# The residual's bias moved to GpSimd, token numbers written ahead, and pair loads held behind the stores

### What is the reference?

```python
h = edge(x)                                   # (8, 256, 256)
h = h + attention(layernorm(h))               # 16 heads of 16 rows
n = layernorm(h)
p = softmax(n @ Wg.T); top2 -> weights, normalised by (sum + 1e-9)
for e in range(8):
    a, b = split(n @ W1[e].T + b1[e])
    out += ((a * sigmoid(b)) @ Wo.T + bo) * comb[..., e]
return h + out
```

### Which lines change?

The bias leaves VectorE altogether: the residuals of all images are stored without it, and GpSimd adds `bo*wsum` to all 16 tiles, half a tile at a time in two operations, eight tiles between the stores of expert tiles 22 to 36 and eight behind the last store. The token numbers are written into the rows as soon as the buffer is free, and not right before the scatter. The last stage's pair loads wait: two go out when the real tiles' stores have landed, the other 14 when every store has landed, those of padding too. On VectorE in the expert stage the low part of the rows comes ahead of the row numbers, and the bias offsets are read ahead.

```diff
@@ SyncE
-            if s - 3 in range(IMAGES - 4):
+            if live(s - 3):
                 sp.wait_ge(S["h2_made"], 2 * (s - 2))
                 store_residual(s - 3)
-            if s >= IMAGES:
-                sp.wait_ge(S["res_made"], 2 * (s - IMAGES + 1))
-                store_residual(s - 4)
-        sp.wait_ge(S["res_made"], 8)
-        store_residual(IMAGES - 1)
         for t in range(TILES):
-            if t == LAST // (TOP * H):
+            if t == 2:
+                for p in range(2):
+                    sp.wait_ge(e_stored[p], 16 * ((MAX_TILES + 1 - p) // 2))
                 sp.wait_ge(S["e_a_done"], MAX_TILES)
@@ GpSimd
         def scatter(u):
-            nonlocal steps
-            pool.wait_ge(S["xn2_made"], u + 1)
-            pool.tensor_copy(xn2[u % NX][:, :, D + 1], cst[:, C_TOKEN + 2 * u:C_TOKEN + 2 * u + 2]).then_inc(S["pool_step"], 1)
-            steps += 1
-            pool.wait_ge(S["pool_step"], steps)
+            pool.wait_ge(S["tokens_set"], u + 1)
             pool.wait_ge(S["places_made"], u + 1)
+        def set_tokens(u):
+            if u >= NX:
+                pool.wait_ge(scattered[u % NX], 64 * (u // NX))
+            pool.tensor_copy(xn2[u % NX][:, :, D + 1], cst[:, C_TOKEN + 2 * u:C_TOKEN + 2 * u + 2]).then_inc(S["tokens_set"], 1)
...
+        def c_bias(t):
+            for half in range(2):
+                if t or half:
+                    pool.wait_ge(S["c_biased"], 2 * t + half)
+                pool.tensor_scalar(bias_part, bo_all[:, half * P:(half + 1) * P], wsum[:, t:t + 1], None, ALU.mult)\
+                    .then_inc(S["c_bias_part"], 1)
+                pool.wait_ge(S["c_bias_part"], 2 * t + half + 1)
+                row = res_in[:, t * D + half * P:t * D + (half + 1) * P]
+                pool.tensor_tensor(row, row, bias_part, ALU.add).then_inc(S["c_biased"], 1)
         for j in range(MAX_TILES):
...
+            if j == MAX_TILES - 1 - TILES:
+                pool.wait_ge(S["wsum_made"], IMAGES)
+                pool.wait_ge(S["small_in"], 80)
+                pool.wait_ge(S["c_res"], 16 * TILES // 2)
+            if j >= MAX_TILES - 1 - TILES and (MAX_TILES - 1 - j) % 2 == 0 and j < MAX_TILES - 1:
+                c_bias((j - (MAX_TILES - 1 - TILES)) // 2)
+        pool.wait_ge(S["c_res_late"], 16 * TILES // 2)
+        for t in range(TILES // 2, TILES):
+            c_bias(t)
@@ VectorE
-        def add_bias(u):
-            dve.wait_ge(S["wsum_made"], u + 1)
-            dve.wait_ge(S["small_in"], 80)
-            dve.wait_ge(S["xn2_made"], u + 1)
-            h = h_all[:, u % 4]
-            for t in range(2):
-                dve.scalar_tensor_tensor(h[:, t], bo_all[:, :], wsum[:, 2 * u + t:2 * u + t + 1], h[:, t], ALU.mult, ALU.add)\
-                   .then_inc(S["res_made"], 1)
-            if s == IMAGES:
-                add_bias(IMAGES - 4)
-                    if s < STEPS - 1:
-                        add_bias(s - 3)
-        add_bias(IMAGES - 1)
         def e_low(j, p):
+            at = ds(j, 1)
             dve.wait_ge(S["e_hi"], j + 1)
-            at = ds(j, 1)
+            dve.tensor_tensor(xT_e[:, p, 1], ps_et[p][:, 0:KD * P].rearrange("p (k n) -> p k n", k=KD),
+                              xT_e[:, p, 0].bitcast(F32), ALU.subtract).then_inc(S["e_split"], 1)
             dve.scalar_tensor_tensor(e_row[:, at], e_in[:, p, D:D + 1], tile_e[:, at], e_in[:, p, D + 1:D + 2],
                                      ALU.not_equal, ALU.add).then_inc(S["e_row_made"], 1)
-            dve.tensor_tensor(xT_e[:, p, 1], ps_et[p][:, 0:KD * P].rearrange("p (k n) -> p k n", k=KD),
-                              xT_e[:, p, 0].bitcast(F32), ALU.subtract).then_inc(S["e_split"], 1)
...
         def two_tiles(i):
+            off = [bias_at(2 * i + p) for p in range(2)]
             e_low(2 * i + 1, 1)
-            e_gate(2 * i, 0, 16 * i)
+            e_gate(2 * i, 0, off[0], 16 * i)
...
-        def c_bias(t):
-            row = res_in[:, ds(t * D, D)]
-            dve.scalar_tensor_tensor(row, bo_all[:, :], wsum[:, ds(t, 1)], row, ALU.mult, ALU.add).then_inc(S["c_biased"], 1)
...
         def c_result(t, b, turn, first=False):
             dve.wait_ge(S["c_y"], t + 1)
+            dve.wait_ge(S["c_biased"], 2 * t + 2)
...
-        dve.wait_ge(S["c_biased"], LATER)
-        dve.wait_ge(S["c_res_late"], 16 * TILES // 2)
```

More of the change, by code:

```diff
@@ L189, in _build @@
     ident = cst[:, C_ID:C_ID + P]
+    bias_part = cst[:, C_MASK:C_MASK + P]
     before = sb("before", [P, P], BF16)
@@ L256, in _build @@
         "s_done masked_made probs_made pT_done pT_made pv_done srec_made h2_made mv2_made rstd2_made xn2_made "
-        "xn2T_done xn2T_made gate_done gate_read logit_made gexp_made hits_made rank_done rank_read places_made "
-        "res_made wsum_made counts_made e_row_made count_done tables_made b1_in wo_in wo_hi wo_split w1_hi_made w1_lo_made "
+        "xn2T_done xn2T_made gate_done gate_read logit_made gexp_made hits_made rank_done rank_read places_made tokens_set "
+        "wsum_made counts_made e_row_made count_done tables_made b1_in wo_in wo_hi wo_split w1_hi_made w1_lo_made "
         "e_T e_hi e_split e_b_done e_a_done e_b_made e_sig_made e_a_read e_out_made "
-        "c_res c_res_late c_biased c_first c_sum c_T c_hi c_split c_y c_out dve_step pool_step").split()}
+        "c_res c_res_late c_biased c_bias_part c_first c_sum c_T c_hi c_split c_y c_out dve_step pool_step").split()}
     padded = [sem(f"padded{i}") for i in range(2)]
@@ L680, in _ @@
                 inverse_deviation(1, s - 2, "mv2_made", "rstd2_made")
+                set_tokens(s - 2)
             for c in SPLIT_AT[s]:
@@ L687, in _ @@
         inverse_deviation(1, u - 1, "mv2_made", "rstd2_made")
+        set_tokens(u - 1)
         split_low(CHUNKS - 4)
@@ L690, in _ @@
         inverse_deviation(1, u, "mv2_made", "rstd2_made")
+        set_tokens(u)
         split_low(CHUNKS - 3)
@@ L1004, in e_low, with e_gate @@
         def e_low(j, p):
+            at = ds(j, 1)
             dve.wait_ge(S["e_hi"], j + 1)
-            at = ds(j, 1)
+            dve.tensor_tensor(xT_e[:, p, 1], ps_et[p][:, 0:KD * P].rearrange("p (k n) -> p k n", k=KD),
+                              xT_e[:, p, 0].bitcast(F32), ALU.subtract).then_inc(S["e_split"], 1)
             dve.scalar_tensor_tensor(e_row[:, at], e_in[:, p, D:D + 1], tile_e[:, at], e_in[:, p, D + 1:D + 2],
                                      ALU.not_equal, ALU.add).then_inc(S["e_row_made"], 1)
-            dve.tensor_tensor(xT_e[:, p, 1], ps_et[p][:, 0:KD * P].rearrange("p (k n) -> p k n", k=KD),
-                              xT_e[:, p, 0].bitcast(F32), ALU.subtract).then_inc(S["e_split"], 1)
-        def e_gate(j, p, stored, first=False):
-            off = dve.value_load(tab_b[0:1, ds(j, 1)], min_val=0, max_val=(EXPERTS - 1) * 2 * H)
+        def e_gate(j, p, off, stored, first=False):
             dve.wait_ge(S["e_b_done"], j + 1)
@@ L1024, in e_gate, with bias_at @@
             dve.tensor_tensor(e_out[:, p], e_a[:, p], e_b[:, p], ALU.mult).then_inc(S["e_out_made"], 1)
+        def bias_at(j):
+            return dve.value_load(tab_b[0:1, ds(j, 1)], min_val=0, max_val=(EXPERTS - 1) * 2 * H)
+        off = [bias_at(j) for j in range(2)]
         e_low(0, 0)
         e_low(1, 1)
-        e_gate(0, 0, 0, True)
+        e_gate(0, 0, off[0], 0, True)
         e_low(2, 0)
-        e_gate(1, 1, 0, True)
+        e_gate(1, 1, off[1], 0, True)
         def two_tiles(i):
+            off = [bias_at(2 * i + p) for p in range(2)]
             e_low(2 * i + 1, 1)
-            e_gate(2 * i, 0, 16 * i)
+            e_gate(2 * i, 0, off[0], 16 * i)
             e_low(2 * i + 2, 0)
-            e_gate(2 * i + 1, 1, 16 * i)
-        def c_bias(t):
-            row = res_in[:, ds(t * D, D)]
-            dve.scalar_tensor_tensor(row, bo_all[:, :], wsum[:, ds(t, 1)], row, ALU.mult, ALU.add).then_inc(S["c_biased"], 1)
-        LATER = 2 * (IMAGES - 4)
-        FROM = MAX_TILES // 2 - 1 - LATER
-        with dve.Fori(1, FROM) as i:
-            two_tiles(i)
[L1047 to L1052, removed]
+            e_gate(2 * i + 1, 1, off[1], 16 * i)
+        with dve.Fori(1, MAX_TILES // 2 - 1) as i:
+            two_tiles(i)
         dve.wait_ge(S["wo_hi"], 1)
@@ L1056, in _ @@
         two_tiles(MAX_TILES // 2 - 1)
-        e_gate(MAX_TILES - 1, 0, 16 * (MAX_TILES // 2))
+        e_gate(MAX_TILES - 1, 0, bias_at(MAX_TILES - 1), 16 * (MAX_TILES // 2))
         def c_sum(t, b, loaded):
```

### Where does the old version spend its time?

The page is one execution under the profiler, slowest core; times in us unless marked ns, Lnnn a source line. Parts: engine busy times, 40 slices in busy tenths (PEclk is TensorE's granted clock), DMA queues, the critical chain, the costliest instruction groups (busy, mean ns, idle before and its releaser), DMA issues. The chain is left out here.

```text
span 326.7 us, 6523 instructions
## 1 busy us (share of the span) xinstructions
PE 270.1 (83%) x1507; PEld 228.9 (70%) x1508; DVE 234.7 (72%) x674; ACT 132.0 (40%) x271; POOL 144.1 (44%) x212
## 2 busy tenths in 40 slices
PE   0348999997999987440399999999999999749996
PEld 0326988986989976430278888787777777549996
DVE  4934476886778568565158888887888888747994
ACT  1332667644575473340222233233232333335671
POOL 0007469698788788778313233323233233310000
PEclk9995999999999999655579999999999999958999
DMA  6575375265433801799124444464443543699722
GB/s 196 172 266 195 123 242 160 73 210 169 151 125 95 313 17 65 235 390 305 57 91 134 161 161 134 156 224 142 150 161 120 170 141 117 205 410 385 273 76 69
DMA packets 32882, 57.49 MB, mean 176 GB/s; under 512 B 4766, under 2 KB 23982, under 8 KB 32622
## 3 DMA queue, kind: packets, MB, share of 16 engines
q1 hardware_dynamic: 24256, 39.76, 37.2%
q0 software_dynamic: 4656, 14.46, 11.7%
q10 hardware_dynamic: 3950, 3.04, 3.2%
HBM read 38.45 MB, written 20.63 MB: 181 GB/s over the span
## 5 line engine op out<-in xcount | busy, mean ns | idle before, releaser
L1249 PE MATMUL bank<-w_hi,xT 128*128 x312 | 108.4, 411 | 1.4 <-DVE xT L1009 1.4
L701 POOL DMA_INDIRECT by_token<-work x39 | 38.5, 986 | 94.3 <-DVE work L1007 85.6
L1249 PEld LDWEIGHTS bank<-w_hi,xT 128*128 128x128 f32 x312 | 59.7, 191 | 16.0 <-issue 3.0
L1249 PE MATMUL bank<-w_lo,xT 128*128 x156 | 62.7, 402 | 0.0
L570 ACT ACTIVATE e_b<-e_b 128x512 f32<-128x512 f32 x39 | 24.7, 632 | 86.1 <-DVE e_b L1017 86.1
L1109 PE MATMUL both<-gray_r,front_w 128*128 128x512 f32 x144 | 42.1, 442 | 16.6 <-DVE gray_r L761 16.6
L637 POOL TENSOR_TENSOR w_lo<-w_raw,w_hi 128x256 fp32r<-128x256 f32 x64 | 49.1, 801 | 0.0
L1109 PEld LDWEIGHTS both<-gray_r,front_w 128*128 128x128 f32 x144 | 29.3, 213 | 22.9 <-issue 12.9
L1017 DVE TENSOR_TENSOR e_b<-bank,b_all 128x512 f32<-128x512 f32 x39 | 27.0, 691 | 12.5 <-issue 8.9
L1249 PEld LDWEIGHTS bank<-w_lo,xT 128*128 128x128 f32 x156 | 30.0, 192 | 5.4
L1024 DVE TENSOR_TENSOR work<-e_a,e_b 128x512 f32<-128x512 f32 x39 | 27.0, 693 | 8.4 <-DMA by_token<-work 3.3
(11 more groups left out here) (146 smaller groups left out, 459.0 us busy)
## 6 DMA issues: line engine op xcount, KB each, us to landing
w_raw<-w1T SPq DMA_DIRECT2D x16, 512.0 KB, 4.5
pair<-by_token SPq DMA_DIRECT2D x16, 512.0 KB, 6.2
shared<-x SPq DMA_DIRECT2D x8, 768.0 KB, 6.7
e_in<-rows_in SPq DMA_DIRECT2D x38, 129.0 KB, 2.1
b_all<-b SPq DMA_DIRECT2D x8, 512.0 KB, 8.8
resid<-work SPq DMA_DIRECT2D x8, 256.0 KB, 3.7
work<-resid SPq DMA_DIRECT2D x16, 128.0 KB, 2.4
out<-result ACTq DMA_DIRECT2D x16, 128.0 KB, 1.7
```

What stands on the lines that cost most here:

```text
L701: pool.indirect_dma_start(by_token, bass.IndirectOffsetOnAxis(ap=e_row[:, j:j + 1], axis=0), e_out[:, j % 2, :], None).then_inc(e_stored[j ...
L1249: last = pe.matmul(ps[:, :], xT_e[:, p, g, k, :], (w1_hi, w1_lo)[f][:, ds(off + k * 2 * H + col, H)], start=(n == 0), stop=(n == 3 * KD - 1))
```

### How long did it take before?

| what | value |
|---|---|
| time of the profiled execution, its span | 328.77 us, 326.7 us |
| busy PE / DVE / ACT / POOL | 270.1 / 234.7 / 132.0 / 144.1 us |
| 125 to 160 us (end of the front): PE busy, granted clock | 11.45 us, 0.61 |
| 210 to 280 us (experts): PE busy, granted clock | 69.29 us, 1.00 |
| 280 to 291 us (handoff): PE busy, granted clock | 5.37 us, 0.79 |
| 300 to 327 us (last stage): PE busy, granted clock | 24.02 us, 1.00 |
| store of a tile of experts, issues from 270 to 300 us, to landing | 2.7 / 4.8 / 7.5 us (least, median, most) |

### Did it help?

New time over old: 1.0216, so slower.

The kernel became slower: 335.34 us (median of 4 runs, 334.23 to 337.23) against 327.94 us for the kernel before, measured beside it; ratio 1.0216, 95% interval 1.0121 to 1.031. So the loss is clear of the noise; whether it is more than 2% the interval leaves open. The profiled execution took 336.3 us, its span 334.5 us against 326.7 us.

The account below looks back on a forecast made before the run. The prediction took TensorE to bound the expert stage and VectorE's 1.85 us a tile the last stage; 327.05 - 1 - 2 + 1.5 gave about 325.5 us, between 320.5 and 329.5 us.

Parts of the forecast that it names:

- the step that failed: Long expert stage, TensorE busy 69.3 of 70 us: taking 0.48 us off VectorE every two tiles should give nothing.
- The handoff: Experts to last stage: first transpose about 3 us sooner, mostly lost again as pair 2 waits; 1 us gained.
- the strongest way to the other side: Last stage: sums held up 0.5 us each, TensorE at lower clock; costs 4 and 2 us, ends at 331 us.
- GpSimd beside VectorE in the last stage: Last stage: GpSimd's bias work stretches each of eight VectorE sums by 0.2 us, 1.5 us lost.
- The front: Tail of front stage: without bias operations and token copy there, the last scatter starts about 2 us sooner.

### Why was the prediction wrong?

The prediction was 325.5 us, no change that counts, between 320.5 and 329.5 us; measured were 335.34 us, 2.2% more than the kernel before.

**Main cause, and the step that failed.** The prediction said that the expert stage is bound by TensorE, busy 69.3 of 70 us, and that taking work off VectorE there "should give nothing"; it put the stage at nothing in its sum, and set no price on the two reads of the bias offset into a register, which the change takes together at the head of each pair of expert tiles. Those reads are the main cause: the expert stage took 129.60 us instead of 122.49 us. Moved alone into the kernel before, they took it from 327.19 to 341.58 us; put back alone in the changed kernel, they brought it to 325.53 us, with an expert stage of 120.37 us, at the 3.02 us a tile of the kernel before.

The rows say why. VectorE's sequencer, the part of the engine that issues its work, is at the two reads for 1.6 us (194.5 to 196.1 us), and VectorE stands idle for 1.37 us. What it could spare is less: in the kernel before it is busy 25.23 of the 30 us from 180 to 210 us, at 3.02 us a tile, so it idles 0.48 us a tile, 0.96 us a pair of tiles, and 0.43 us of a pair stood already at a read. By an estimate from these numbers a stall of 1.37 us a pair lengthens the pair by at least 0.4 us (1.37 - 0.96); the pitch, the time from one tile to the next, went from 3.02 to about 3.25 us, 0.46 us a pair. A TensorE that is shown busy all the time proves no slack on the engine that feeds it: VectorE had less than 1 us a pair to spare.

The reads needn't stand ahead of the split, the VectorE operation that the next matmuls need, to do this: together, but behind it, they left the kernel at 334.23 us with the stall (1.31 us) ahead of the next operation. Taken singly, a read runs while VectorE executes the split, and at most 0.5 us of it shows (5.3 us in 13 stretches from 180 to 240 us of the kernel before). Here the load's own record is 306 ns in the median and 554 ns for the longer of two in a row, and with the register operations behind it two take 1.6 us. The page DMA: Bandwidth & Descriptors of the Trainium skill (section on latency and other measured facts) gives a `tensor_load` a floor of about 600 ns. The trace does not agree: its shortest loads take 298 ns.

**The other half of the same step.** Taking the bias off VectorE was not worth nothing: in the kernel before, the last 12 steps from tile to tile, in which VectorE added it, took 3.00 to 3.25 us, 37.3 us in all, and with the reads put back they take 3.02 us each, 36.2 us. (No run parts the bias from the new order of VectorE's operations here.) The expert stage is 120.37 us there against 122.49 us; of these 2.1 us, 1.1 us are from these steps, 0.8 us from the first tiles (6.54 instead of 7.30 us from the first to the third tile's transposes), where the bias isn't added yet. The reads buried both. That the kernel with the reads put back took 325.53 us, nearly the forecast's 325.5 us, is in part luck: in its trace the front gained 2.06 us and the expert stage 2.12 us, and the last stage lost 2.28 us, where 2 us, nothing and 0.5 us had been put.

**The handoff.** From the experts to the last stage the change holds back the loads of the results from the third tile on (pair 2, tile 2). Predicted: the first transpose 3 us sooner, tile 2 near where it was, 1 us gained. The first half held in part: TensorE idles 3.76 us ahead of the first transposes, not 5.63 us, 1.87 us less. (The store that held up the last gate product before did not stand behind sixteen pair loads, as the prediction read: seven had been issued when it landed at 288.14 us.) Tile 2's transposes came 10.7 us behind the last expert product (300.10 - 289.37) against 10.85 us (294.98 - 284.13), as forecast. What the sum left out is the gap that this makes, and the clock behind it: ahead of tile 2's transposes TensorE idled a second time, 1.54 us, where the kernel before had no such gap. The granted clock in the second product was 0.50, the lower level of 1.2 GHz (300.87 to 303.57 us), and 0.59 in the third; the kernel before had 0.76 in the second (295.69 to 297.6 us) and 1.00, 2.4 GHz, in the third. So these products took 2.91 and 2.53 us instead of 2.08 and 1.66 us. From the start of the first product to that of the fourth 11.37 us passed (295.63 to 307.00 us) instead of 7.56 us (292.26 to 299.82 us): 3.81 us lost. The prediction named this as part of the strongest way to the other side and priced it at 2 us. The last stage became 2.56 us longer. With the loads released as before, in the kernel with the reads put back, the time fell from 325.53 us to 322.79 us (0.9926 and 0.9841 of the kernel before), and the stage from 44.85 to 40.91 us in the profiled executions. So holding them back is the second cause; it costs about 3 to 4 us.

**GpSimd beside VectorE in the last stage.** GpSimd adds the bias while VectorE sums the two results of each token. Predicted: 0.2 us on each of eight sums, 1.5 us in all. The mechanism is there, but smaller: a sum takes 752 ns in the median before and after, four of the 16 took 0.83 to 1.02 us where the longest had been 754 ns, and all 16 together took 12.66 us instead of 11.90 us. From the start of the fourth tile's product to that of the sixteenth 23.12 us passed (307.00 to 330.12 us) instead of 22.55 us (299.82 to 322.37 us); no run parts GpSimd's share of these 0.57 us from the rest. In the front of the kernel before, eight bias operations took 482 ns in the median and 1022 ns at most. The page SBUF — State Buffer of the Trainium skill (section on its two separate sides) says that a VectorE operation with two SBUF inputs and a GpSimd operation that reads SBUF exclude each other for a whole instruction. The trace agrees in kind, with single operations longer by 0.27 to 0.54 us (1025 against 752 ns, 1022 against 482 ns). Where the sum was under way first, it was GpSimd that lost the time: its addition begun at 307.23 us, 0.04 us behind a sum, took 1.01 us against a median of 0.46 us. In the expert stage GpSimd's bias work cost nothing that shows: cut to one column it left the stage at 129.69 us against 129.60 us.

**The front.** Predicted 2 us; the first expert product came at 159.77 us instead of 161.64 us, 1.87 us sooner. This term was right, with its mechanism: the masking starts at 128.69 us, where 1.89 us of bias had held it until 130.39 us, and the token copy no longer stands between the scatters. The last scatter starts at 150.26 us instead of 151.84 us, 1.58 us sooner: 1.20 us are there at the first of the last eight (141.22 against 142.42 us), 0.38 us come from the copy.

**What stays open.** With the short operation that makes a tile's row numbers put back ahead of the split on VectorE, and both reads still at the head of the pair, the kernel took 340.6 us and its expert stage 134.25 us against 129.60 us. Of these 4.65 us 3.8 us are VectorE's longer idle time behind the reads (25.9 against 22.1 us); the rest isn't explained. Nor does any record say why TensorE idles ("issue") ahead of the even tile's product when the two reads stand behind the split. And with the reads put back and the pair loads as before the last stage is 1.7 us shorter than in the kernel before (40.91 against 42.57 us, each from one execution). The first product comes 6.65 us behind the last expert product there instead of 8.13 us, and the store that the last gate product needs goes out at 275.33 us, ahead of the first pair load at 276.16 us; in the kernel before it went out at 280.91 us, behind the first at 280.28 us, and held that product up for 3.30 us. That GpSimd's bias makes this order would fit, but wasn't tried.

### What carries over to other kernels?

A read of a value into an engine's register is work of that engine's sequencer: leave it where the engine is executing something, one at a time, and don't gather reads in one place: two together cost 14 us alone here, ahead of the operation that the matmuls need, and left the changed kernel as slow when they stood behind it. Before calling an engine's part free because another is busy all the time, work out its idle time per turn of the loop and hold every new stall against that. When loads are held back so that a store may pass, look at what the late load does to TensorE: here, behind a second gap soon after the first, the granted clock was 0.50 and 0.59 in the next two products, and 1.00 in the second where that gap was missing.

### What did the runs show that was not expected?

- Moving two register reads, which change no arithmetic, cost 14 us alone (ratio 1.0437, 1.0389 to 1.0484), and the other parts of the change hid about half of that (7.4 us are left: 335.34 - 327.94); 4.65 us of it is the new order of VectorE's operations.
- Two register loads in a row: 305 and 554 ns on VectorE's sequencer, with the operations around them 1.6 us for the two.
- The busy time of TensorE stayed at 67.94 of 70 us while it did 7% less (292 matmul records against 315): the modelled ends fill the gaps. The busy time of the weight loads fell with the work (49.98 against 54.01 us).
